# Products of zeros on TensorE in the scatter passes and the relation loop of a graph network kernel

### Which function is being tuned?

```python
edge_index = jnp.stack([src, dst])
h = jnp.maximum(_layernorm(x, axis=-1), 0.0)
x = x + _L0_gnn_ref(h, edge_index, edge_attr_18, ...)       # attention, summed by src
h = jnp.maximum(_layernorm(x, axis=-1), 0.0)
x = x + _L1_gnn_ref(h, edge_attr_64, edge_weight, edge_index, ...)  # attention, summed by dst
h = jnp.maximum(_layernorm(x, axis=-1), 0.0)
x = x + _L2_gnn_ref(h, L2_gnn_weight, L2_gnn_gamma, L2_gnn_beta, src, dst, edge_type_8)
...
# _L2_gnn_ref, the layer of the relation loop:
all_h = jnp.einsum('ni,rio->nro', h, weight)
msg = all_h[src, rel]
agg = jax.ops.segment_sum(msg, dst, num_segments=h.shape[0])
```

### What was edited?

A new function multiplies a 128x128 block of zeros with zeros read four times over (512 columns of bf16) into a PSUM bank that nothing reads. It is called with two products at the end of each pair of tiles in both scatter passes (eight in a step), and with eight products after the first half and eight after the second half of each step of the relation loop. In the scatter passes the bank is 7, in the relation loop 6. Nothing waits for the new products but the next instruction of TensorE.

```diff
+def keep_running(pe, C, bank, products):
+
+    zeros = C.zeros_b[:].unsqueeze(1).to_broadcast([P, 4, P])
+    for _ in range(products):
+        pe.matmul(C.psum[:, bank, :].rearrange("p (i e) -> p i e", i=4), C.zeros_b[:], zeros, start=True, stop=True)
...
-    IOTA, SPARE, TABLE = 7, 1, 6
+    IDLE, SPARE, TABLE = 7, 1, 6
...
                             if ahead and d in (2, 3):
                                 keys(*ahead, d - 2)
                             beside.tensor(pe, j, b, d, tail)
+                            keep_running(pe, C, IDLE, 2)
...
-    IOTA = 7
+    IOTA, IDLE = 7, 6
...
                         for c in (2 * m, 2 * m + 1):
                             last = pe.matmul(sum_of(b, m), hot[:, b % SETS, c, :], rows[:, b % BUFS, c, :],
                                              start=(c % 2 == 0), stop=(c % 2 == 1))
+                        if m == 1:
+                            keep_running(pe, C, IDLE, 8)
                     last.then_inc(step_summed, 1)
+                    keep_running(pe, C, IDLE, 8)
```

### What does the profiler show before the change?

How to read it: one execution, slowest core, us unless ns; L and a number is a source line. 1 busy time by engine, 2 the same in 40 slices (tenths; PEclk the granted TensorE clock), 3 DMA queues, 4 the chain that set the end, 5 groups by cost and what they waited for, 6 DMA issues and landing times. The chain is left out here.

```text
span 7954.8 us, 120419 instructions
## 1 busy us (share of the span) xinstructions
PE 5781.3 (73%) x30934; PEld 4372.7 (55%) x30934; DVE 4816.8 (61%) x15152; ACT 3691.7 (46%) x10957; POOL 5228.4 (66%) x5180
## 2 busy tenths in 40 slices
PE   4677765555559999986999999799555555677674
PEld 3666664555546666663666666565334434454453
DVE  6666666666647777776999999520322223555555
ACT  0333323222237777762788887443000002777773
POOL 2777776777767777761766666410777773777773
PEclk8877777777779999997999999899777777788886
DMA  5222222111135555554666676412444443444443
GB/s 184 59 54 57 58 62 73 35 35 33 35 87 145 144 145 143 144 125 129 194 190 189 189 193 185 131 63 76 108 109 109 108 108 74 110 110 108 110 110 84
DMA packets 1038999, 875.51 MB, mean 110 GB/s; under 512 B 746697, under 2 KB 855265, under 8 KB 1038215
## 3 DMA queue, kind: packets, MB, share of 16 engines
q0 software_dynamic: 259600, 655.15, 30.1%
q1 hardware_dynamic: 723795, 158.04, 10.1%
q10 hardware_dynamic: 54948, 54.63, 2.1%
HBM read 733.27 MB, written 134.17 MB: 109 GB/s over the span
## 5 line engine op out<-in xcount | busy, mean ns | idle before, releaser
L1143 POOL DMA_INDIRECT edges_kv<-kv,edges_rec x1712 | 1883.6, 1100 | 689.9 <-issue 494.0
L1253 PE MATMUL banks<-edges_kv,edges_hot 128*128 128x288 f32 (+2 forms) x5136 | 1488.4, 438 | 332.9 <-DVE edges_kv L1528 233.1
L1253 PEld LDWEIGHTS banks<-edges_kv,edges_hot 128*128 128x128 f32 x5136 | 1023.9, 208 | 642.9 <-issue 335.2
L1709 POOL DMA_INDIRECT edges_rows<-rel,edges_rec x856 | 810.2, 946 | 382.4 <-issue 257.2
L495 POOL DMA_INDIRECT by_src_records<-sort_by_src_rec,sort_pos_i x808 | 796.2, 985 | 370.7 <-issue 225.3
L1143 POOL DMA_INDIRECT edges_kv<-feat,edges_rec x856 | 829.2, 969 | 268.6 <-issue 239.8
L495 POOL DMA_INDIRECT by_dst_records<-sort_by_dst_rec,sort_pos_i x808 | 789.2, 977 | 269.2 <-issue 242.0
L1725 PE MATMUL banks<-edges_rows,edges_hot 128*128 128x256 f32 x1712 | 620.9, 527 | 473.0 <-DMA edges_rows<-rel,edges_rec 426.7
L579 DVE SCALAR_TENSOR_TENSOR sort_junk<-banks,sort_hot_lo 128x128 bf16<-128x128 f32 x1616 | 438.1, 288 | 679.4 <-PE banks L635 665.8
L1725 PEld LDWEIGHTS banks<-edges_rows,edges_hot 128*128 128x128 f32 x1712 | 429.1, 262 | 664.8 <-DMA edges_rows<-rel,edges_rec 265.4
L1370 ACT ACTIVATE edges_off<-columns,edges_column 128x128 bf16<-128x128 f32 x2568 | 784.6, 390 | 0.0
(11 more groups left out here) (431 smaller groups left out, 12048.0 us busy)
## 6 DMA issues: line engine op xcount, KB each, us to landing
edges_kv<-kv,edges_rec POOLq DMA_INDIRECT x1712
sort_feat<-in_edge_attr_dram SPq DMA_DIRECT2D x100, 256.0 KB, 3.5
rel<-tables_stage SPq DMA_DIRECT2D x100, 252.0 KB
by_dst_records<-by_dst_blank ACTq DMA_DIRECT2D x1, 17120.0 KB, 57.2
edges_rec<-by_dst_records SPq DMA_DIRECT2D x26, 640.0 KB
edges_rows<-rel,edges_rec POOLq DMA_INDIRECT x856, 2.7
edges_kv<-feat,edges_rec POOLq DMA_INDIRECT x856
by_src_records<-sort_by_src_rec,sort_pos_i POOLq DMA_INDIRECT x808
```

The lines of the kernel that those rows point to most:

```text
L1143: pool.indirect_dma_start(kv[:, r, c, 0:koff + DIM], None, tab, bass.IndirectOffsetOnAxis(ap=reci[:, b, c, idx:idx + 1], axis=0)).then_inc ...
L1253: last = pe.matmul(ps[:, 6 + m % 2, 0:OW], hot[:, b % 2, c, :], kv[:, b % BUFS, c, koff:koff + OW], start=(c % 2 == 0), stop=(kind != 1 an ...
L1709: pool.indirect_dma_start(rows[:, r, c, :], None, tab, bass.IndirectOffsetOnAxis(ap=reci[:, b, c, idx:idx + 1], axis=0)).then_inc(gathered ...
```

### What were the times without the change?

| | before |
|---|---|
| median of 3 runs | 7952.3 us (7948.62 to 7958.77) |
| profiled execution, its own time | 7956.56 us |
| span of its trace | 7954.8 us |
| mean granted TensorE clock | 0.851 of full speed |
| TensorE matmul busy | 5781.3 us (73%) |
| VectorE busy | 4816.8 us (61%) |
| ScalarE busy | 3691.7 us (46%) |
| GpSimd busy | 5228.4 us (66%) |

### What was expected?

GpSimd was taken to bound all three loops. Gains of perhaps 3 us in pass one's wait and 3 us in the drains, against 2 to 3 us of zeros, gave about -3 us: 7,949 us, range 7,925 to 7,975.

### Did it help?

About level: a run takes 0.21% more time than it did.

The changed kernel takes 7972.34 us (median of 31 runs) against 7956.71 us (31 runs) for the kernel before: a ratio of 1.0021, with a 95% interval from 1.0015 to 1.0026. It is slower by some 16 us. The profiled executions have spans of 7978.8 and 7954.8 us, 24 us apart: the one of the changed kernel took 7980.52 us, 8 us above its median, the one of the kernel before 7956.56 us, at its median. The mean granted clock went from 0.851 to 0.911.

A forecast was written before the change was run, and what follows sets the result against it.

The forecast's parts named there:

- GpSimd bounds the passes and the relation loop, and TensorE's clock is not on the path: All three loops: GpSimd sets the pace, TensorE's work and clock don't; clock expected to rise to 0.9 or more.
- So the zeros don't reach the path: Scatter and relation steps: 1.8 us and 3.7 us more of TensorE per step fit; kernel time shows no change.
- The spacing of 1.29 us: First scatter pass: GpSimd starts an indirect DMA every 1.29 us, 960 us for 744.
- The 19 us for which GpSimd "waits" in pass one: First scatter pass: GpSimd waits 19 us, of which perhaps 3 us would be gained.
- 2 to 3 us of zeros ahead of the barrier: Behind the relation loop: zeros ahead of the barrier there would cost 2 to 3 us.
- 3 us from a warmer clock in the drains: Where the loops drain: a warmer TensorE clock would gain 3 us.
- The fit of the zeros: TensorE has room: 1.8 us more in a scatter step of 10.3 us, 3.7 us in a relation step of 10.0.
- The way to a slower kernel that was named: Relation loop: clock stays near 0.75, TensorE needs 10.8 us against 10.0, 80 us over 107 steps, 8,030 us; slower 0.10.

The follow-up runs named there:

- a second kernel with unchanged passes: Products of zeros in the relation loop alone, those of the scatter passes removed from the changed kernel: 7951.89 us, ratio 0.9999 to the kernel before.

### Why was the prediction wrong?

The prediction was no change, at 7,949 us; the kernel became slower by 0.21% (0.15 to 0.26%), at 7972.34 us against 7956.71. That lies inside the stated range of 7,925 to 7,975 us, but by the width of the range and not by the reasoning: no term of the sum stood for what happened, and a slower kernel had a chance of 0.10.

The main cause of the outcome: GpSimd issues the indirect DMAs that bound the two scatter passes, and its DMA instruction is held while VectorE builds a one-hot of which both operands lie in SBUF. The instruction lasts 0.968 us, and up to 1.49 us when it starts beside a 0.68 us one-hot. In the profile of the kernel before this lengthened the instructions of both passes by 21 us, with the zeros by 35 us. That is 14 us of the 15 us by which the two passes took longer in the profiles; the medians are 16 us apart. Each kernel was profiled once, and a second kernel with unchanged passes differed from the first by 5.6 us in the same sum, so the 14 us are no exact price. The removal shows the cause: with the counting row of the one-hots in PSUM no instruction is lengthened but one at the start, and the kernel took 7939.27 us without zeros and 7939.27 us with those of the scatter passes, 0.21% and 0.17% faster than the kernel before beside it.

- **GpSimd bounds the passes and the relation loop, and TensorE's clock is not on the path.** Right. The clock rose from 0.76 to 0.91 and from 0.74 to 0.85 in the passes and from 0.76 to 0.97 in the relation loop, and no gain is seen; 0.9 or more had been expected in all three. With zeros in the relation loop alone the ratio was 0.9999 (0.999 to 1.0008).
- **So the zeros don't reach the path.** This is the step that failed. "TensorE's work is not on the path" was taken to mean that GpSimd's spacing stays as it is. The spacing of 1.29 us was read as one number, 0.986 us of instruction and 0.30 of issue, but the 0.986 was a mean of a fixed 0.968 and of some instructions lengthened by VectorE, which waits for TensorE in between: 665.8 us of VectorE's idle time in the passes of the kernel before end with TensorE's lookups. An engine off the path can set when another one runs, and that one held the bounding engine. The sum had no term for it; it measured some 14 us in the profiles. The trace of the kernel before held the sign: instructions of one shape with a median of 968 ns and a longest of 1,487.
- **The 19 us for which GpSimd "waits" in pass one.** Three of them were to be won, and nothing was. They are not waits. In the trace VectorE's places are ready about 20 us ahead of GpSimd in the first pass and 30 us in the second, apart from the start. Apart from one pause of 30 us near the start of the first pass, no gap between two DMA instructions of a pass is over 0.35 us: the 0.3 us put down to a place is the same gap that other instructions show as issue.
- **2 to 3 us of zeros ahead of the barrier, 3 us from a warmer clock in the drains.** Zeros in the relation loop alone changed the time by less than the interval, so neither term was seen.
- **The fit of the zeros.** Right in substance: at the higher clock the old products shrank (those of the relation loop from 620.9 to 443.9 us busy), and TensorE kept up: GpSimd waited 3.3 us in sum for its products in the relation loop, and 3.4 before. A product of zeros was reckoned at 0.23 us at the full clock and 0.46 at half, from other products; most of those measured start 0.21 us apart, some 0.42. The way to a slower kernel that was named, a clock stuck at 0.75, didn't occur. Its price of 80 us doesn't follow from its own terms: 10.8 us against 10.0 over 107 steps is 86 us.

The Trainium skill, page "SBUF — State Buffer", section "Who interferes with whom", says that a VectorE instruction with two SBUF inputs contends with a GpSimd instruction that reads SBUF, and that one with at most one such input doesn't, outside of VectorE's fast modes with two ports. The runs agree: 1.22 us one-hots with both operands in SBUF lengthened the DMA instructions up to 2.03 us, and those of 1.21 us with one operand in PSUM left them at 0.967. The same section tells of a probe in which a tensor_tensor didn't stall DMAs issued by GpSimd; here, for indirect DMAs whose indices lie in SBUF, it did, and the measurement decides.

What stays open is why the zeros make the meetings more frequent. 167 of the 299 long one-hots started in the 0.6 us ahead of a DMA instruction with zeros, 95 without. Starts spread evenly over GpSimd's 1.27 us would give 141 (299 x 0.6 / 1.27), and with the counting row in PSUM, where nothing holds GpSimd, it was 135 without zeros and 143 with them. So the kernel before had a favourable pattern and the zeros broke it, as far as one profile of each can tell. But moving the long one-hot by 0.26 us without zeros left the time unchanged (ratio 1.0, 0.9991 to 1.0009), and no run isolates which delay shapes the pattern. The size of the loss differs with the form as well: with zeros in another bank it was 0.14% (0.05 to 0.23%), and its one profile, the fastest of eleven executions, shows no lengthening beyond that of before.

### What carries over to other kernels?

When one engine bounds a stage with equal instructions, compare the median of one with its mean and its longest before you take the spacing for fixed: here 968 ns against 985 and 1,487 told of an engine that held it. Where GpSimd issues indirect DMAs without a pause, try one operand of VectorE's long two-operand instructions in PSUM, even if the instruction gets slower: 1.21 us instead of 0.68 made this kernel 0.21% faster, while the same slower form with both operands in SBUF made it 1.5% slower. Work that warms TensorE's clock brought nothing in stages that GpSimd bounds, and moving the timing of engines off the path can cost time. The gathers of the attention loops show the same sign (median 954 ns, longest 2,316 in the kernel before); no run tested what holds them.

### What did the runs show of the hardware?

- GpSimd's indirect DMA instruction of the scatter passes takes 0.963 to 0.984 us where nothing holds it. Beside a VectorE tensor_tensor with both operands in SBUF that began over 0.05 us ahead of it, it is lengthened by what that instruction has left, less about 0.13 us: up to 1.49 us beside one of 0.68 us, up to 2.03 us beside one of 1.22 us. One that begins behind the DMA instruction's start doesn't lengthen it. The page and the timeline show the hold as a longer instruction, not as idle time.
- With the counting row as float32 in SBUF the one-hot of 1,024 elements takes 1.218 us, in PSUM 1.214 us, as bfloat16 in SBUF 0.683 us.
- In the relation loop the granted clock went from 0.76 to 0.97 with the products of zeros; TensorE was busy for 462.77 of 800 us before and for 611.88 with them.
